# Value stage of a convolution and attention kernel: three taps of one tile move from VectorE to ScalarE products and accumulating DMAs, and one tap moves from TensorE to VectorE

**Profiler page.** One profiled execution on the slowest core, in us unless ns is written; L12 is line 12 of the kernel. 1 busy time (PEld: TensorE's weight loads), 2 busy tenths in 40 slices (PEclk: granted clock), 3 DMA queues, 4 the chain that ended last, 5 costly groups with the idle time before them and its releaser, 6 DMA issues. The chain is left out here.

```text
span 7182.4 us, 74131 instructions
## 1 busy us (share of the span) xinstructions
PE 6452.5 (90%) x26770; PEld 3286.1 (46%) x26770; DVE 6399.1 (89%) x5008; ACT 3734.5 (52%) x4785; POOL 126.2 (2%) x414
## 2 busy tenths in 40 slices
PE   0059999999979999999979999999995999979998
PEld 0025555555545555555544444444442444434444
DVE  7769999999969999999969999999995888867776
ACT  0026556555545565565545666666654777732221
POOL 0000000000000000000000000000000111100000
PEclk9999999999989999999989999999997999989999
DMA  9941111111011111111114555555555899979997
GB/s 257 250 102 34 28 35 35 26 35 35 18 36 28 35 31 30 35 32 29 26 64 141 176 175 176 172 179 176 168 175 153 224 256 263 260 273 390 380 383 316
DMA packets 696452, 1012.18 MB, mean 141 GB/s; under 512 B 12800, under 2 KB 603616, under 8 KB 653248
## 3 DMA queue, kind: packets, MB, share of 16 engines
q1 hardware_dynamic: 696256, 1009.52, 45.1%
HBM read 707.48 MB, written 301.99 MB: 141 GB/s over the span
## 5 line engine op out<-in xcount | busy, mean ns | idle before, releaser
L538 DVE SCALAR_TENSOR_TENSOR acc<-y,v,acc 128x2048 f32<-128x2048 f32 x1344 | 3050.8, 2342 | 140.9 <-ACT acc L466 70.8
L925 DVE SCALAR_TENSOR_TENSOR acc<-y,v,acc 128x2048 f32<-128x2048 f32 x672 | 1529.3, 2336 | 30.3 <-ACT acc L837 30.3
L349 PE MATMUL y_ps<-x_in,wfold 96*128 96x512 f32 x3072 | 1461.2, 600 | 10.6 <-issue 7.1
L396 PE MATMUL tap_ps<-y,diag 128*128 128x512 f32 x2560 | 1112.0, 593 | 0.4
L447 ACT ACTIVATE y<-y_ps,bias_y 128x512 f32<-128x512 f32 x768 | 527.3, 687 | 606.5 <-PE y_ps L349 606.5
L396 PEld LDWEIGHTS tap_ps<-y,diag 128*128 128x128 f32 x2560 | 479.1, 189 | 587.8 <-issue 584.1
L349 PEld LDWEIGHTS y_ps<-x_in,wfold 96*128 96x128 f32 x3072 | 534.8, 191 | 435.9 <-issue 430.3
L466 ACT ACTIVATE acc<-tap_ps,v 128x512 f32<-128x512 f32 x512 | 351.9, 687 | 704.0 <-PE tap_ps L396 704.0
L363 PEld LDWEIGHTS t_ps<-sel,acc 128*128 128x128 f32 x3072 | 387.9, 142 | 454.9 <-issue 353.3
L363 PE MATMUL t_ps<-sel,acc 128*128 128x128 f32 x3072 | 508.8, 275 | 70.3 <-DVE acc L538 52.5
L1060 ACT ACTIVATE h_u<-h_x,u_add,u_mul 128x1024 f32<-128x1024 f32 x192 | 417.7, 2242 | 182.0 <-DVE h_h L1154 161.6
(11 more groups left out here) (179 smaller groups left out, 7014.1 us busy)
## 6 DMA issues: line engine op xcount, KB each, us to landing
x_in<-x_cm SPq DMA_DIRECT2D x64, 1536.0 KB, 9.0
x_half<-xc SPq DMA_DIRECT2D x64, 1536.0 KB, 10.3
res<-xc SPq DMA_DIRECT2D x64, 1536.0 KB, 10.7
x_d<-xb SPq DMA_DIRECT2D x96, 1024.0 KB, 8.5
h_x<-x_d SPq DMA_DIRECT2D x96, 1024.0 KB, 9.1
part_d<-h_x SPq DMA_DIRECT2D x96, 1024.0 KB, 8.5
w_x<-x_d SPq DMA_DIRECT2D x48, 2048.0 KB, 17.2
w_p<-part_d SPq DMA_DIRECT2D x48, 2048.0 KB, 12.9
```

What stands on the lines that cost most here:

```text
L349: ins = nc.tensor.matmul(dst[:, 0:n], wfold[:, k, 128 * j:128 * j + 128], xt[:, k, u * 512:u * 512 + n], start=(k == 0), stop=(k == 1))
L396: ins = nc.tensor.matmul(tap_ps[u % 2][:, :], diag[:, pe_taps.index((j, (dy, dx))), :], yview(y[s][j], dy, dx, q * UR, UR), start=(n == 0) ...
L538: nc.vector.scalar_tensor_tensor(a, yview(y[s][j], dy, dx, 0, R), v128[:, j, tap:tap + 1], a, ALU.mult, ALU.add).then_inc(s_dw, 1)
L925: nc.vector.scalar_tensor_tensor(a, y[s][j][:, dy:dy + R, dx:dx + W], v128[:, 3 if j < 2 else 4, tap:tap + 1], a, ALU.mult, ALU.add).then_ ...
```

**Starting point.**

- time, median of 3 runs: 7197.14 us (7179.23 to 7201.5)
- profiled execution: time / span: 7184.25 us / 7182.4 us
- granted TensorE clock, mean of the core: 0.979
- whole span, busy: PE 6452.5 us (90%), DVE 6399.1 us (89%), ACT 3734.5 us (52%), POOL 126.2 us (2%)
- L925, DVE taps of the value stage: x672, 1529.3 us busy, mean 2336 ns
- L770, PE taps of the value stage: x1024 records, 448.0 us busy
- L911, DVE residual additions: x128, median 1739 ns
- L855, ACT square of 128x1024: x192, 1.05 us each in the timeline
- L837, ACT start of an accumulator, 128x2048: x64, median 2090 ns; ACT idle before it 104.7 us in 30 waits, released by PE mix_ps L668
- L844, ACT eviction of tile 0's taps: x128, median 680 ns

**Computes.**

```python
# layer 0
qkv = conv1x1(groupnorm(x), w_qkv) + b_qkv           # 192 -> 576 channels
qkv = depthwise3x3(qkv, w_dw, groups=576) + b_dw     # nine taps per channel
q, k, v = split(qkv)
attn = softmax(normalize(q) @ normalize(k).T * temperature)   # 48 x 48 per head
x = x + conv1x1(attn @ v, w_out) + b_out
# layer 1: x = x + sum of recurrences h_t = h_{t-1} @ A + Bv * x_t
#          along rows, columns and two diagonals of groupnorm(x)
```

**Modification.**

- Tile 0: TensorE computes three taps instead of four; VectorE adds six instead of five.
- Tile 1: after ScalarE has started the accumulator with tap 0, it multiplies taps 1, 2 and 3, each in two halves of 128x1024, into two buffers `v_prod` (one for each half). GpSimd issues for each half a DMA that adds the buffer into `acc` in SBUF. A product waits until the addition before it from the same buffer has landed. VectorE adds the last five taps instead of eight, after all six additions have landed.
- VectorE so has 6 + 5 + 8 = 19 operations per strip.
- `sel` and other constants are released after the first stages to make room; a separate copy of the identity, made once, stays.

```diff
-V_PE_TAPS = (ALL_TAPS[:4], (), ())
+V_PE_TAPS = (ALL_TAPS[:3], (), ())
+V_DMA_TAPS = ALL_TAPS[1:4]
...
-    ops = dve_order(V_PE_TAPS)
+    ops = dve_order((V_PE_TAPS[0], ALL_TAPS[:1 + len(V_DMA_TAPS)], V_PE_TAPS[2]))
+    NPR = 2 * len(V_DMA_TAPS)
+    NR = R // 2
...
+        prod = [sb(ctx, f"v_prod{h}", [128, HPX]) for h in range(2)]
...
             def _(pool):
+                for c in range(NCH):
+                    pool.wait_ge(s_acc, 2 * c + 1)
+                    for k in range(NPR):
+                        h = k % 2
+                        pool.wait_ge(s_prod, NPR * c + k + 1)
+                        pool.dma_start(acc[c % 2][1][:, h * HPX:(h + 1) * HPX], prod[h][:, :], accum_op=ALU.add).then_inc(s_added[h], 16)
...
+                def product(c, k):
+                    tap, h = V_DMA_TAPS[k // 2], k % 2
+                    dy, dx = tap
+                    before = NPR // 2 * c + k // 2
+                    if before > 0:
+                        act.wait_ge(s_added[h], 16 * before)
+                    nc.scalar.activation(prod[h][:, :].rearrange("p (r w) -> p r w", w=W), y[c % 2][1][:, dy + NR * h:dy + NR * h + NR, dx:dx + W],
+                                         ACT.Copy, scale=v128[:, 3, VEC_TAP + 3 * dy + dx:VEC_TAP + 3 * dy + dx + 1]).then_inc(s_prod, 1)
...
                         for j in (1, 2):
                             start_acc(c + 1, j)
+                        for k in range(2):
+                            product(c + 1, k)
                         evict_taps(c + 1, 0)
                     for j in range(3):
                         if nxt:
+                            if j < 2:
+                                for k in range(2):
+                                    product(c + 1, 2 + 2 * j + k)
                             evict_taps(c + 1, j + 1)
                         if prev:
                             square_and_copy(c - 1, 1, j)
...
                             dve.wait_ge(s_acc, 2 * c + j)
+                            if j == 1:
+                                for h in range(2):
+                                    dve.wait_ge(s_added[h], 16 * (NPR // 2) * (c + 1))
```

More of the change, by code:

```diff
@@ L103, in build @@
         with ExitStack() as conv:
-            sel = sb(conv, "sel", [128, 3, 384])
-            gavg = sb(conv, "gavg", [KC, KC])
             gmat = sb(conv, "gmat", [128, 4, 128])
-            mask = sb(conv, "mask", [KC, KC])
             v128 = sb(conv, "v128", [128, 5, 11])
[L109 to L115, removed]
+            ident = sb(conv, "ident", [128, 128])
             bias_y = sb(conv, "bias_y", [128, 4, 2])
@@ L127, in build @@
             with ExitStack() as first:
+                sel = sb(first, "sel", [128, 3, 384])
+                gavg = sb(first, "gavg", [KC, KC])
+                mask = sb(first, "mask", [KC, KC])
+                v96 = sb(first, "v96", [KC, 2, 6])
+                wout = sb(first, "wout", [KC, 2, C])
+                scale1 = sb(first, "scale1", [KC, 4])
+                shift1 = sb(first, "shift1", [KC, 4])
+                gn_tmp = sb(first, "gn_tmp", [KC, 20])
+                moments = sb(first, "moments", [KC, 4, 2])
                 wraw = sb(first, "wraw", [KC, 2, 3 * C])
@@ L134, in build @@
                     NPX=NPX, UNITS=UNITS, NCH=NCH, x_cm=x_cm, x_in=x_in, acc=acc, y=y, sel=sel, gavg=gavg, mask=mask,
-                    v128=v128, v96=v96, v_scan=v_scan, amat=amat, wout=wout, wraw=wraw, wfold=wfold, bias_y=bias_y, bias_yc=bias_yc,
+                    v128=v128, v96=v96, v_scan=v_scan, amat=amat, wout=wout, wraw=wraw, wfold=wfold, bias_y=bias_y, bias_yc=bias_yc, ident=ident,
                     scale=scale1, shift=shift1, gn_tmp=gn_tmp, moments=moments, w_qkv=w_qkv, w_out=w_out, a_mat=a_mat,
@@ L146, in build @@
                             b=b, NPX=NPX, UNITS=UNITS, UR=UR, NCH=NCH, PT=PT, H=H, W=W, x_cm=x_cm, x_in=x_in, y=y, acc=acc,
-                            wfold=wfold[b], bias_y=bias_y, v128=v128, ident=ident, gram=gram, sq_norm=sq_norm)
+                            wfold=wfold[b], bias_y=bias_y, v128=v128, ident=sel[:, 0, 0:128], gram=gram, sq_norm=sq_norm)
                         attention_phase(nc, sb, pb, sem,
@@ L154, in build @@
                 NPX=NPX, UNITS=UNITS, UR=UR, NCH=NCH, H=H, W=W, xc=xc, x1_d=x1_d, y=y, acc=acc,
-                w=(wv_a, wv_b, wv_d), m=(vm_a, vm_b, vm_d), bias_y=bias_y, bias_yc=bias_yc, v128=v128, ident=ident,
+                w=(wv_a, wv_b, wv_d), m=(vm_a, vm_b, vm_d), bias_y=bias_y, bias_yc=bias_yc, v128=v128, ident=ident[:, :],
                 gmat=gmat, v_scan=v_scan, co=co)
@@ L165, in stats_phase @@
 def stats_phase(nc, sb, pb, sem, loop, *, NPX, UNITS, NCH, x_cm, x_in, acc, y, sel, gavg, mask, v128, v96, v_scan,
-                amat, wout, wraw, wfold, bias_y, bias_yc, scale, shift, gn_tmp, moments, w_qkv, w_out, a_mat, vec128, vec96, vec_scan,
+                amat, wout, wraw, wfold, bias_y, bias_yc, ident, scale, shift, gn_tmp, moments, w_qkv, w_out, a_mat, vec128, vec96, vec_scan,
                 select, gavg_d, mask_d, w_v, wv_raw, wv_a, wv_b, wv_d, gmat, g_mat):
@@ L269, in _ @@
                 nc.vector.tensor_copy(scale_t[:, :], ps[:, 9:12]).then_inc(s_fold, 1)
-                dve.wait_ge(s_fold, 10)
+                nc.vector.tensor_copy(ident[:, :], sel[:, 0, 0:128]).then_inc(s_fold, 1)
+                dve.wait_ge(s_fold, 11)
                 for dst, at, j in ((wv_a[0], 0, 0), (wv_a[1], 0, 1), (wv_b, C, 2), (wv_d, C + 128, 2)):
@@ L273, in _ @@
                     nc.vector.tensor_scalar(dst[:, :], wv_raw[:, at:at + n], scale_t[:, j:j + 1], None, ALU.mult).then_inc(s_fold, 1)
-                dve.wait_ge(s_fold, 14)
+                dve.wait_ge(s_fold, 15)
 ALL_TAPS = tuple((dy, dx) for dy in range(3) for dx in range(3))
 QK_PE_TAPS = (ALL_TAPS[:3], ALL_TAPS[:2], ())
-V_PE_TAPS = (ALL_TAPS[:4], (), ())
+V_PE_TAPS = (ALL_TAPS[:3], (), ())
+V_DMA_TAPS = ALL_TAPS[1:4]
 def dve_order(pe_taps):
@@ L685, in v_phase @@
     s_acc, s_dw, s_diag = sem("v_acc_started"), sem("v_dw_ops"), sem("v_diag")
+    s_prod, s_added = sem("v_products"), [sem(f"v_products_added{h}") for h in range(2)]
     s_mix, s_x1, s_cp = sem("v_mixed"), sem("v_x1"), sem("v_copied")
@@ L870, in _ @@
                     evict_taps(0, q)
+                for k in range(NPR):
+                    product(0, k)
                 for c in range(NCH + 1):
```

**Outcome.** The edit cost 3.1% of the run time.

| | before | after |
|---|---|---|
| time, median | 7199.32 us (4 runs, 7179.23 to 7202.98) | 7415.65 us (4 runs, 7387.79 to 7422.84) |
| ratio after / before | | 1.0307, 95% interval 1.0287 to 1.0327 |
| profiled span | 7182.4 us | 7417.9 us |
| value stage, first residual addition of the first strip to that of the last, divided by 31 | (5477.55 - 3800.47)/31 = 54.10 us | (5714.89 - 3837.99)/31 = 60.55 us |

What follows compares the result with a forecast made beforehand. ScalarE's ordered loop was taken to bound each strip: 21.6 + 2.8 + 30.3 gives 54.7 us, with waits of 4.3 and 1.1 about 60.1 us. That is 6 us more, 190 us over 31 strips: 7385 us, range 7260 to 7600.

Steps and rivals of the forecast that it cites:

- TensorE and VectorE each save time: Value stage, per strip: VectorE loses two of 21 taps, 4.6 us; TensorE 3.5 us, leaving 50.7 us if it alone bounds.
- The loop through ScalarE: Value stage: ScalarE's stretch, edge copies with first evictions, and six TensorE units take 54.7 us per strip before addition waits.
- A product was put at 1.04 us: ScalarE's six products per strip: each half of a 128x2048 activation, 1.04 us, adding 6.2 us to its serial stretch.
- 21.6 in the sum: ScalarE's serial stretch per strip, from accumulator starts to edge copies, with six products added: 21.6 us.
- Waits for additions: ScalarE, per strip: the third product waits 4.3 us and the fifth 1.1 us for earlier additions to land.
- An addition was estimated at 6 us: One 512 KB accumulating DMA: 6 us to land, between 4 and 10, from 1024 KB taking 8.5 us.
- 31 strips of 6 us, 190 us: Whole value stage: each strip takes about 60.1 us, 6 us more, over 31 strips 190 us.
- The strongest way to the other side: ScalarE's loop does not bind, TensorE's 3.5 us per strip come out whole, 7090 us; faster given 7%.

**Why the prediction was right.**

The forecast was 7385 us and slower by 2.6%; the measured time was 7415.65 us, against 7199.32 us before.

**The main cause.** In the value stage ScalarE works in program order between the last mixing unit of one strip and the second convolution unit of the next, and that stretch had only some 5.5 us to spare: 2.3 us in which ScalarE waited for TensorE, and 3.2 us between ScalarE's eviction and TensorE's next convolution unit. The change puts six products, 6.3 us, and the waits for their accumulating DMAs, 5.8 us a strip on average, into it. With products and additions both left out the kernel took 7086.65 us; with the products alone 7215.99 us; with both, as changed, 7415.65 us. So 129 us are ScalarE's work and 200 us the waits for additions (19 us of them in the first strip), against a gain of 110 us (7197.07 - 7086.65, measured side by side).

**TensorE and VectorE each save time, and TensorE would then set 50.7 us per strip: right.** Without products and additions a strip took 50.58 us with TensorE busy 1000 of 1000 us.

**The loop through ScalarE takes 54.7 us even without a wait, so the gain is gone: right.** With the products and no additions a strip took 54.73 us, 0.63 us more than before. A product was put at 1.04 us and took 1.15, but consecutive ones overlap: ScalarE's stretch took 21.4 us, against 21.6 in the sum.

**Waits for additions add 4.3 + 1.1 = 5.4 us: the sum was right by luck, its parts were not.** An addition was estimated at 6 us for want of a row. The first came back 5.2 us after its product's end (4.7 us median from issue to landing), so the third product waited 3.5 us. The second was issued 0.9 us later by GpSimd and came back after 6.7 us, so the fourth product waited 1.4 us, where none was foreseen; the fifth did not wait, where 1.1 us were foreseen, and the sixth waited 0.5 us. Two waits that the sum had too long, by 0.8 and 1.1 us, and two that it did not have, of 1.4 and 0.5 us, cancel in this strip; over all 31 strips the average is 5.8 us. The Trainium skill, page "DMA: Bandwidth & Descriptors", section "Anatomy of one DMA — SWDGE (gpsimd) path", fits the time of one DMA with 2.0 us plus its bytes over 436 GB/s. An estimate by it is 3.2 us for 512 KB; the traces show 4.7 us for the accumulating one inside SBUF, and the measurement decides.

**31 strips of 6 us, 190 us: mis-sized.** The strips cost 31 x 6.45 = 200 us. The first strip was left out of the sum: with no other work of ScalarE between them its products run one addition after another, VectorE waits 15.6 us for them, and the strip up to its first residual addition takes 19 us more than before (75.8 instead of 56.7 us; 57.1 us with the products alone). These 19 us and the 10 us of the 31 strips are nearly all of the 31 us between the forecast and the time.

**The strongest way to the other side, that products fit into ScalarE's gaps and additions land fast:** it didn't happen. ScalarE was busy only 61% before, but its idle time lay mostly in the waits for convolution units (269 of 380 idle us between 4000 and 5000 us of the span), not in this stretch.

**What the DMA traffic costs was no term of the sum, rightly.** With the six additions per strip, of zeros, but no products the kernel took 7091.12 us, 4.5 us from the one with neither, at a DMA share of 0.89.

**Order matters beside amount.** With the same products and additions but a start of an accumulator, two evictions and a square-and-copy between the pairs, the kernel took 7316.32 us, 99 us less than the change, and still slower than before, as the products' own time stays in the stretch. Its waits for additions were 58.6 us in the whole stage instead of 190.3 us.

**What to carry to other kernels.**

An engine that is 61% busy can have no room at all where work is to be put: look for the ordered stretch that other engines hang on, add up its rows and close the loop before giving it more. Work handed to a DMA and waited for two instructions later costs its round trip, here 5 to 7 us, less what those two instructions take; between filling a buffer and filling it again the program needs other work as long as that round trip. To tell such a wait from the traffic that it comes with, run the same transfers with nobody waiting for them.

**What the runs showed of the hardware.**

- Accumulating DMAs of 512 KB inside SBUF from GpSimd's queue landed in a median of 4.7 us, 4.5 us at best. At a DMA share of 0.89 the median was 5.6 us and the longest 10.5 us; GpSimd's issue took 0.86 us. Six per strip left the busy time of TensorE (1000 of 1000 us) and VectorE (983.1 against 982.8 us) as it was.
- TensorE came back from some waits at its lower clock. In the kernel after, an idle gap of 4.97 us was followed by 5.2 us at a granted 0.50 to 0.58, near the 1.2 GHz level, in which the six matmul records of a unit took 5.19 us instead of the 2.84 us of the unit before; a record of usually 592 ns took up to 1222 ns. In the kernel with ScalarE's work in another order a gap of 3.53 us was followed by 0.58. The length of the gap alone does not tell what follows. In the kernel with products alone gaps of 2.1 us where the loop closes were mostly followed by a clock of 1.00, but one of 2.11 us by 0.54; in another strip of the kernel with the other order a gap of 3.53 us was followed by 1.00. The Trainium skill, page "TensorE: Matmul & The Clock Gate", section "The HAM clock gate", describes a clock that goes to half when TensorE has been idle. The trace agrees, with 0.50 after the gap of 4.97 us, though not every gap of these runs was followed by the lower clock. In the strip with the gap of 4.97 us it costs the changed kernel nothing, since TensorE is ready 0.29 us before ScalarE releases the next unit; in the kernel with the other order, where the slow matmuls stand on the loop, it cost 1.65 us in one strip.
